# The bias product moves from GpSimd to VectorE, and the group statistics stand between the two projections

### What is the reference?

```python
def _L0_conv_ref(x, ...):
    ...
    qn = q / jnp.maximum(jnp.linalg.norm(q, axis=-1, keepdims=True), 1e-12)
    kn = k / jnp.maximum(jnp.linalg.norm(k, axis=-1, keepdims=True), 1e-12)
    logits = jnp.einsum('bhnd,bhmd->bhnm', qn, kn) * scale
    ...
    logits = logits + 16.0 * jax.nn.sigmoid(bias)
    ...
    scores = jax.nn.softmax(logits, axis=-1)
    o = jnp.einsum('bhnm,bhmd->bhnd', scores, v)
    ...
x = x + _L0_conv_ref(_gn(x), ...)
x = x + _L1_conv_ref(_gn(x), ...)
```

### What does the change do?

The two bias products of each image are issued by VectorE, the first ahead of the normalisation of queries and keys (`unit_qk`), the second behind it; GpSimd keeps the residual. On TensorE the group averages (`groups`) stand between the two halves of the projection, and no longer at the end of the step. On VectorE the variances that follow from them stand ahead of `norms` and `outputs`.

```diff
--- before.py
+++ after.py
@@ -465,8 +465,8 @@
                 nc.tensor.matmul(E[:, :], spread, rdx, start=True, stop=True).then_inc(spread_done, 1)
 
             pipeline(pe, images, [(scores, 0), (project_v, 1), (output, -1), (bounds, 1), (turn, 2), (sums, 0), (weigh, 0),
-                                  (lambda i: project(i, 0), 3), (lambda i: project(i, 1), 3), (spread_sums, 0), (turn_c, 1),
-                                  (groups, 4)], LAGS, once=(TABLE_STEP, prepare))
+                                  (lambda i: project(i, 0), 3), (groups, 4), (lambda i: project(i, 1), 3), (spread_sums, 0),
+                                  (turn_c, 1)], LAGS, once=(TABLE_STEP, prepare))
 
         @block.scalar
         def _(act):
@@ -622,6 +622,17 @@
                 wait(dve, spread_done, i.plus(-1).count(1))
                 nc.vector.tensor_tensor(rdx.rearrange("p (n q) -> p n q", q=WTOK), rd[:, :].unsqueeze(1).to_broadcast([P, 8, WTOK]),
                                         block_of[:, :].unsqueeze(2).to_broadcast([P, 8, WTOK]), ALU.mult).then_inc(rdx_done, 1)
+
+            def add_bias(i, part):
+
+                wait(dve, exp_done, i.count(2, part + 1))
+                if part == 0:
+                    wait(dve, tab_in, 32)
+                both = (weights[i.k][:, part * 1024:(part + 1) * 1024]
+                        .rearrange("p (n w q) -> p n w q", w=WINDOWS, q=WTOK))
+                bias = ebias[:, 2 * part:2 * part + 2, :, :].rearrange("p r o q -> p (r o) q")
+                nc.vector.tensor_tensor(both, both, bias.unsqueeze(2).to_broadcast([P, 4, WINDOWS, WTOK]),
+                                        ALU.mult).then_inc(biased, 1)
 
             def norms(i, t):
 
@@ -726,9 +737,9 @@
                 nc.vector.scalar_tensor_tensor(out=half[:, :, 2], in0=half[:, :, 2], scalar=2.0 / TOKENS, in1=mm[:, :],
                                                op0=ALU.mult, op1=ALU.add).then_inc(stats, 1)
 
-            pipeline(dve, images, [(unit_qk, 2), (lambda i: take_max(i, 0), 1), (lambda i: take_max(i, 1), 1),
+            pipeline(dve, images, [(lambda i: add_bias(i, 0), 0), (unit_qk, 2), (lambda i: add_bias(i, 1), 0), (lambda i: take_max(i, 0), 1), (lambda i: take_max(i, 1), 1),
                                    (invert_sums, 0), (spread_blocks, 0), (stats_next, -1), (stats_first, 5),
-                                   (lambda i: norms(i, 0), 3), (lambda i: norms(i, 1), 3), (outputs, 0), (variances, 4),
+                                   (variances, 4), (lambda i: norms(i, 0), 3), (lambda i: norms(i, 1), 3), (outputs, 0),
                                    (seeds, 4, 1), (roots, 4, 1)], LAGS,
                      once=(TABLE_STEP, prepare))
 
@@ -740,16 +751,6 @@
                 nc.gpsimd.memset(vw[k][:], 0.0).then_inc(z_in, 1)
             nc.gpsimd.memset(sel, 0.0).then_inc(z_in, 1)
             nc.gpsimd.memset(rs[:], 1.0).then_inc(z_in, 1)
-            pool.wait_ge(tab_in, 32)
-
-            def add_bias(i, part):
-
-                wait(pool, exp_done, i.count(2, part + 1))
-                both = (weights[i.k][:, part * 1024:(part + 1) * 1024]
-                        .rearrange("p (n w q) -> p n w q", w=WINDOWS, q=WTOK))
-                bias = ebias[:, 2 * part:2 * part + 2, :, :].rearrange("p r o q -> p (r o) q")
-                nc.gpsimd.tensor_tensor(both, both, bias.unsqueeze(2).to_broadcast([P, 4, WINDOWS, WTOK]),
-                                        ALU.mult).then_inc(biased, 1)
 
             def residual(i):
 
@@ -763,8 +764,7 @@
                         nc.gpsimd.tensor_tensor(part(new, rd_, cd), part(old, r0, c0), part(zb[:, :, :], r0, c0),
                                                 ALU.add).then_inc(x1_done, 1)
 
-            pipeline(pool, images, [(lambda i: add_bias(i, 0), 0), (lambda i: add_bias(i, 1), 0), (residual, -1)],
-                     LAGS)
+            pipeline(pool, images, [(residual, -1)], LAGS)
 
 
 class Burst:
```

### What did one profiled run look like?

One profiled execution on the slowest core, in us unless ns is written; L12 is line 12 of the kernel. 1 busy time (PEld: TensorE's weight loads), 2 busy tenths in 40 slices (PEclk: granted clock), 3 DMA queues, 4 the chain that ended last, 5 costly groups with the idle time before them and its releaser, 6 DMA issues.

```text
span 1427.8 us, 51609 instructions
## 1 busy us (share of the span) xinstructions
PE 1282.2 (90%) x21788; PEld 933.9 (65%) x21788; DVE 831.6 (58%) x1559; ACT 648.6 (45%) x1115; POOL 348.1 (24%) x336
## 2 busy tenths in 40 slices
PE   6688888888888888975999999999999999999996
PEld 3466666666666666763667777777777777777754
DVE  2565888786868886644445555555555545555531
ACT  2355555555445544530344444444444444444441
POOL 0033333333333333351121111121121121121210
PEclk9799999999999999997999999999999999999987
DMA  2000000000000000000011221112111121111212
GB/s 72 14 24 17 18 15 13 16 13 18 15 18 15 15 15 2 4 3 33 1 23 27 43 42 26 41 25 44 33 33 40 26 44 33 33 40 26 44 25 65
DMA packets 161790, 37.65 MB, mean 26 GB/s; under 512 B 136068, under 2 KB 160918, under 8 KB 161686
## 3 DMA queue, kind: packets, MB, share of 16 engines
q1 hardware_dynamic: 160632, 35.96, 11.5%
q10 hardware_dynamic: 1056, 0.13, 0.1%
HBM read 19.17 MB, written 16.78 MB: 25 GB/s over the span
## 4 chain that ended last, share of the span: by engine, by line
PE 52%; ACT 1%; DVE 0%; DMA 0%; issue 0%
PE psG L970 10%; PE psA L1043 8%; PE psA L1027 7%; PE psG L997 7%; PE psG L1006 6%; PE psE L1099 4%; PE psA L1055 4%; PE psG L982 3%; PE psA L1081 2%; PE psE L1067 1%; PE psE L1091 1%; ACT probs L1125 1%; DVE cm L1176 0%; DMA scratch_heads<-on 0%; DMA rows<-scratch_heads 0%
## 5 line engine op out<-in xcount | busy, mean ns | idle before, releaser
L1176 DVE TENSOR_REDUCE cm<-psG 128x4 f32<-128x1024 f32 (+1 forms) x256 | 245.2, 958 | 315.1 <-PE psG L1006 315.1
L1125 ACT ACTIVATE probs<-psG 128x1024 f32<-128x1024 f32 (+1 forms) x256 | 207.7, 811 | 233.6 <-PE psG L982 233.6
L1228 POOL TENSOR_SCALAR_AFFINE_SELECT probs<-probs 128x1024 f32<-128x1024 f32 x128 | 139.8, 1092 | 612.4 <-ACT probs L1125 612.4
L751 POOL TENSOR_TENSOR probs<-probs,ebias 128x1024 f32<-128x1024 f32 x64 | 149.6, 2359 | 430.0 <-ACT probs L522 430.0
L970 PE MATMUL psG<-stack 32*128 32x512 f32 (+1 forms) x1024 | 237.3, 540 | 7.9 <-ACT probs L1125 7.8
L997 PE MATMUL psG<-stack 32*128 32x256 f32 (+1 forms) x2048 | 237.2, 349 | 5.3 <-DVE cm L1176 4.1
L997 PEld LDWEIGHTS psG<-stack 32*128 32x128 f32 x2048 | 155.4, 185 | 12.8 <-DVE cm L1176 5.2
L443 PE MATMUL psA<-probs,xh 128*128 128x512 f32 x256 | 121.6, 619 | 9.6 <-ACT xh L562 5.3
L1043 PE MATMUL psA<-xh,wqk 128*128 128x256 f32 x512 | 124.3, 387 | 5.6 <-DVE xh L1207 5.6
L970 PEld LDWEIGHTS psG<-stack 32*128 32x128 f32 x1024 | 77.6, 185 | 74.7 <-issue 58.5
L696 DVE TENSOR_REDUCE cm<-psG 128x16 f32<-128x1024 f32 x64 | 75.1, 1215 | 55.3 <-PE psG L370 55.3
(11 more groups left out here) (137 smaller groups left out, 2124.7 us busy)
## 6 DMA issues: line engine op xcount, KB each, us to landing
X<-in_xr SPq DMA_DIRECT2D x32, 256.0 KB, 2.7
scratch_heads<-on SPq DMA_DIRECT2D x64, 128.0 KB, 3.0
rows<-scratch_heads SPq DMA_DIRECT2D x32, 256.0 KB, 3.1
out<-X SPq DMA_DIRECT2D x32, 256.0 KB, 2.2
probs<-in_wqk SPq DMA_DIRECT2D x1, 512.0 KB, 4.1
wv<-in_wv SPq DMA_DIRECT2D x2, 256.0 KB, 4.4
wqk<-in_wqk SPq DMA_DIRECT2D x1, 512.0 KB, 3.8
probs<-in_wo SPq DMA_DIRECT2D x1, 256.0 KB
```

The lines of the kernel that those rows point to most:

```text
L751: nc.gpsimd.tensor_tensor(both, both, bias.unsqueeze(2).to_broadcast([P, 4, WINDOWS, WTOK]), ALU.mult).then_inc(biased, 1)
L1125: nc.scalar.activation(weights[:, at:at + 4 * b.size].rearrange("p (r x) -> p r x", r=2), banks, ACT.Exp).then_inc(exp_done, 1)
L1176: nc.vector.reduce_max(cm[o][:, b.queries_of, :].rearrange("p (r x) -> p r x", x=COL)[:, first:first + 2, 0:2], banks.rearrange("p r (e k) ...
L1228: nc.gpsimd.affine_select(out=diagonal, in_=diagonal, compare_op=ALU.is_ge, fill=0.0, base=0, pattern=[[0, 8], [sign, P]], channel_multipl ...
```

### How long did it take before?

| | before |
|---|---|
| median of 3 runs | 1417.8 us (1410.46 to 1425.14) |
| profiled execution: its own time, span | 1429.56 us, 1427.8 us |
| PE busy in the span | 1282.2 us (90%) |
| DVE busy | 831.6 us (58%) |
| ACT busy | 648.6 us (45%) |
| POOL busy | 348.1 us (24%) |
| PE / DVE / ACT / POOL busy in 200 to 300 us | 84.11 / 81.12 / 52.19 / 36.91 us |

### What did the forecast say?

TensorE was taken to set the first layer's pace, idling mostly for VectorE. Savings of 1.16 and 0.4 us an image, 1.56 us times 32 images, gave 50 us; less 10 us, the forecast was 1,378 us, range 1,355 to 1,402 us.

### Faster or slower?

Change in run time: -4.6%.

| | before | after |
|---|---|---|
| median of 4 runs | 1419.7 us (1410.46 to 1425.14) | 1353.53 us (1345.0 to 1355.79) |
| profiled execution: span | 1427.8 us | 1352.2 us |
| PE busy in the span, mean granted clock | 1282.2 us, 0.961 | 1261.8 us, 0.977 |
| DVE busy | 831.6 us | 819.2 us |
| POOL busy | 348.1 us | 200.5 us |

The ratio is 0.9541, with a 95% interval of 0.9477 to 0.9605: 66 us less. The profiled execution of before (1429.56 us) counts as a slow one, some 10 us above its median, so the two traces differ by 75.6 us and sizes read from the pair come out somewhat larger than those of the medians.

The account below looks back on a forecast made before the run.

Parts of the forecast that it names:

- With the product gone from GpSimd the two should shrink: VectorE lines 686 and 688, ahead of the normalisation: about 1.5 us less each, ending TensorE's 1.16 us wait at line 407.
- About half: First layer, TensorE's scores (line 339) waiting for group variances, 0.81 us an image: about half goes, counted as 0.4 us.
- I take off 10 us for new waits: First layer: 10 us deducted from the 50 us gain for new waits behind the longer VectorE queue.
- the closing sum: First layer: 1.56 us an image from both TensorE waits, times 32 images is 50 us, less 10 us for new waits.

### Why the prediction had the cause and not the size

The forecast was 1378 us with a range of 1355 to 1402 us; the kernel took 1353.53 us, where the kernel before took 1419.7 us. The direction was right, and the time lies just under the range: 66 us gained where about 40 were forecast.

**The main cause** is that the last two operations of VectorE's Newton steps (iterations for inverse roots) no longer run into GpSimd's bias product. That is worth 32 to 35 of the 66 us. In the kernel before, GpSimd began that product (two instructions of 2.36 us) up to 0.11 us before VectorE began them, in 16 of 22 images; a multiplication of 128 x 32 numbers, 0.19 us when GpSimd is quiet, then took 2.31 us, and the one behind it, two columns wide, 2.36 us. The normalisation of queries and keys stood behind both, and TensorE's transposes behind the normalisation: 34.6 us of waiting between 60 and 620 us. After the change this wait is 2.8 us. The proof is three runs. With nothing changed but GpSimd's start, put off until the Newton steps had ended, the kernel took 1383.39 us against 1418.61 us for the kernel before on the same chip. With the new order of the statistics alone, the products still on GpSimd, it took 1362.04 us, and the two operations slipped through just ahead of GpSimd, by 0.09 and 0.20 us in one image. With 0.41 us of work put in front of the Newton steps in that kernel, they were caught again, at 2.28 and 2.36 us in one image (means 1.28 and 1.77 us), and it took 1394.2 us.

**"With the product gone from GpSimd the two should shrink": the mechanism was right, the credit was not.** The forecast gave 37 of its 50 us to the move of the product and 13 us to the order of the statistics. Measured, the order alone brings 57 of the 66 us, because it does both things: it frees the scores from the variances, and it ends the Newton steps 0.3 to 0.4 us earlier against GpSimd's start, enough to pass it. The move alone in the old order took 1400.58 us, 18 us less than before: it too ended the collision (0.19 and 0.15 us for the two operations), but the scores still waited for the variances, and unexplained gaps in TensorE's queue grew, from 16.1 to 26.8 us between 100 and 500 us; how much of the missing time is theirs is not shown. What the move adds to the order is some 9 us (1362.04 to 1353.53 us) and safety. With the same 0.41 us of extra work on VectorE, the kernel with both parts took 1355.93 us, and the one with the order alone 1394.2 us.

The Trainium skill's page "SBUF — State Buffer", section "Who interferes with whom", says that a VectorE instruction with two inputs in SBUF contends with a GpSimd instruction that reads SBUF, and that the later one waits for the whole of the other. The traces agree: the operations caught have both inputs in SBUF and end with a GpSimd instruction, while the normalisation, one of whose inputs is in PSUM, took its usual 1.29 us for two beside a running GpSimd product.

**"About half" of the second wait was right in kind and too large in size.** The forecast was that the scores' wait for the variances would halve, because the copy of the bounds would then come last. The wait became one for that copy, as forecast. Between 60 and 620 us it fell from 25.4 us (27 times, on the variances) and 0.9 us (on the copy) to 18.3 us (32 times, on the copy): 8 us, not 13.

**"I take off 10 us for new waits" failed.** These were to form behind VectorE's longer queue. VectorE's two products cost 1.22 us each, as estimated, but no queue formed: its load an image went from 14.1 to 13.4 us, the normalisation ended 1.6 us before TensorE asked for it, and 0.41 us more on VectorE changed the time by under 3 us. The new waits on VectorE in the first layer add up to about 3 us (1.6 us for its product, 1.6 us ahead of the spreading of the sums).

**What the sum left out is TensorE's own speed.** In the pair of traces, 75.6 us apart, TensorE's idle time fell by 55.2 us (span minus busy: 145.6 to 90.4 us) and its busy time by 20.4 us, for the same 21,788 matmuls. Cut where the first layer's last matmul has ended, before (two rows) and after (two rows; length, then busy us and count of PE, PEld, DVE, ACT and POOL, granted clock, DMA share, GB/s):

```profile
0.00:648.00 648.00, 533.05 (x13594) 404.36 (x13594) 450.50 (x991) 311.49 (x571) 205.33 (x202) 0.95 0.06 17
648.00:1428.00 780.00, 749.18 (x8194) 529.59 (x8194) 381.09 (x568) 337.14 (x544) 142.80 (x136) 0.97 0.17 34
0.00:578.00 578.00, 518.59 (x13594) 386.93 (x13594) 438.18 (x1055) 307.55 (x571) 57.29 (x137) 0.97 0.07 19
578.00:1353.00 775.00, 743.20 (x8194) 527.38 (x8194) 381.06 (x568) 337.32 (x544) 143.22 (x137) 0.98 0.17 34
```

So 14.4 us of the busy time went in the first layer; the other 6.0 us lie in the second layer, which the change does not touch. The first layer as a whole ends 69.7 us earlier (645.6 to 575.9 us). Of its idle time, 31.8 us are the wait at the transposes, 8 us that at the scores, 11 us the gaps without a visible cause (from 19.7 to 8.7 us), and 4.4 us the row sums' wait for the bias product (from 6.0 us, in the last images above all, to 1.6 us).

The busy time goes with the granted clock: the seven runs of the kernel before have means of 0.958 to 0.971, the four of the changed kernel 0.976 to 0.981. Here is the kernel before in stretches of 2 us around one of the long waits (columns as above):

```profile
294.00:296.00 2.00, 0.88 (x63) 0.61 (x47) 1.86 (x2) 0.65 (x3) 2.00 (x2) 1.00 0.00 0
296.00:298.00 2.00, 0.91 (x8) 0.85 (x8) 2.00 (x3) 1.62 (x5) 1.24 (x4) 1.00 0.00 0
298.00:300.00 2.00, 2.00 (x74) 1.89 (x76) 1.30 (x2) 1.54 (x3) 0.00 (x0) 0.55 0.00 0
300.00:302.00 2.00, 2.00 (x68) 1.79 (x58) 1.80 (x4) 0.13 (x1) 0.00 (x0) 0.60 0.00 0
302.00:304.00 2.00, 2.00 (x6) 0.84 (x5) 1.09 (x5) 0.78 (x2) 0.00 (x0) 1.00 0.09 16
```

After a wait of 2.2 us the engine runs for about 4 us near the lower of its two levels, 1.2 instead of 2.4 GHz; the 64 weighting matmuls in there take 1.94 us, and 1.08 us in a step at full clock. Between 100 and 570 us the clock falls so twelve times before and twice after, each time at a wait of 1.6 to 2.5 us. But not each such wait brings it: of the fourteen waits of 2.0 to 2.2 us at the transposes there, eight did and six did not. The size of this share changes with the execution. It shows between two other kernels as well, the new order with and without the 0.41 us: the wait at the transposes grows by 26.5 us (3.9 to 30.4 us), and TensorE's busy time by 16.3 us (1263.5 to 1279.8 us), of which half, 8.1 us, lies in the first layer (519.9 to 528.0 us).

**The step that failed** is thus the closing sum, 50 us less 10. It added up the two waits by their own length, took 10 us off, and put all else at nothing: the slow stretches behind waits (14.4 us in the first layer of this pair of traces), the gaps without a visible cause (11 us) and the row sums' wait for the product (4.4 us). These are some 30 us gained, and the 10 us for new waits came to about 3 us. The 13 us for the second wait, which came to 8 us, went the other way.

### What carries over to other kernels?

When a tiny operation on VectorE has a mean many times its shortest time, look at what GpSimd runs beside it, and at who starts first: a lead of 0.1 to 0.2 us on either side decided some 30 us here. Reordering can end such a collision for free, but it is only as good as its margin; taking the work off GpSimd, or letting GpSimd wait until VectorE's short chain is done, ends it for good. Price a TensorE wait by the stretch behind it too: where the granted clock falls after the wait, the matmuls that follow belong to its cost. And when busy time changes, see first in which layer: a part of it lay where nothing had been changed.

### What was not expected of the hardware?

Two products with both inputs in SBUF hold each other up in both directions: with an idle product on GpSimd beside VectorE's, VectorE's went from 1217 to 2001 ns and GpSimd's took 3099 ns (2359 ns in the kernel before), and the kernel from 1353.53 to 1389.54 us.

TensorE's gaps with no visible cause ahead of the scores and the value projection depend on the kernel: 6.4 us between 100 and 500 us with GpSimd's product delayed, 7.7 us after the whole change, and 26.8 us with the product moved in the old order. The packets of the instruction queue go the same way, with 70, 79 and 106 in the three traces (88 before). They agree in time as well: over the eight traces, between 100 and 500 us, 60 of the 65 such gaps of over 0.6 us have a packet of that queue beginning within the gap or up to 2.5 us ahead of it, and so have only 5 of 161 waits of that length whose end a tile explains. That these gaps are fetches of instructions when the loop turns fits this but is not shown; no run changed the fetches alone.
